# Gathering expert rows in four column quarters and turning them on VectorE in a mixture-of-experts layer

### What does this kernel compute?

```python
def _L0_xattn_ref(x1, x2, ...):            # fake-quantised (8 bit) product
    return jnp.matmul(fake_quant(x1), fake_quant(x2))

def _L0_ffn_ref(x, W_gate, b_gate, W_e, b_e):
    logits = x @ W_gate + b_gate
    _, top_idx = jax.lax.top_k(logits, 2)
    y_all = jax.nn.relu(jnp.einsum('bsd,edh->bseh', x, W_e) + b_e)
    y = jnp.take_along_axis(y_all, top_idx[..., None], axis=2)
    return y.mean(axis=2)

# x (2,512,1024), ctx (2,1024,1024), W_e (8,1024,1024), b_e (8,1024), float32
x = x + jnp.tanh(g_xattn[0]) * _L0_xattn_ref(_layernorm(x), ctx, ...)
x = x + jnp.tanh(g_ffn[0]) * _L0_ffn_ref(_layernorm(x), W_gate, b_gate, W_e, b_e)
```

### What was edited?

Weights reach the kernel in another row order, set when the inputs are laid out: partition 32q + f of an expert now holds rows 256q + 32k + f for k from 0 to 7, contiguous in DRAM. The gather of a slot becomes four, b from 0 to 3, of 128 pieces of 1 KB: in gather b, partition 32q + r receives quarter q of token 32b + r. One VectorE transpose, which turns 32x32 blocks in place, then writes the rows' turned form into PSUM. The quarter indices are made by four small matmuls with a spread matrix. GpSimd does not wait for its own scatter; it waits for the one before just ahead of issuing a scatter. The low parts of the first two weight chunks of expert 0 are made before routing ends, and the last two stores of x are issued by GpSimd.

```diff
-    w_t = W_e.rearrange("e (k p) h -> p e k h", p=P)
+    w_t = W_e.rearrange("e p k h -> p e k h")
+    NQ = 4
+    QD = D // NQ
+    QP = P // NQ
+    y_quarters = y_dram.rearrange("t (q d) -> (t q) d", q=NQ)
...
             for i in range(2, NT):
                 add_rowsum(i)
+            for i in (NT - 2, NT - 1):
+                pool.wait_ge(s_oa, i + 1)
+                pool.dma_start(out_t[i], xt[:, i, :]).then_inc(s_sc, 16)
...
-                pool.tensor_copy(gidx[:, q:q + 1], idx[:, bass.ds(col, 1)]).then_inc(s_pool, 1)
+                pool.tensor_copy(gidx[:, q, :], qidx[:, bass.ds(col, 1), :].rearrange("p c b -> p (c b)")).then_inc(s_pool, 1)
                 pool.wait_ge(s_pool, step)
                 settle(pool)
-                pool.indirect_dma_start(out=y_rows[q][:, :], out_offset=None, in_=y_dram[:, :],
-                                        in_offset=bass.IndirectOffsetOnAxis(ap=gidx[:, q:q + 1], axis=0)
-                                        ).then_inc(s_g[q], 16)
+                for b in range(NQ):
+                    pool.indirect_dma_start(out=y_rows[q][:, b * QD:(b + 1) * QD], out_offset=None, in_=y_quarters[:, :],
+                                            in_offset=bass.IndirectOffsetOnAxis(ap=gidx[:, q, b:b + 1], axis=0)
+                                            ).then_inc(s_g[q], 16)
...
                 pool.wait_ge(s_pool, slot * 2 + 4)
+                pool.wait_ge(s_sc, slot * 16 + 32)
+                settle(pool)
                 pool.wait_ge(s_post, slot + 1)
                 settle(pool)
                 pool.indirect_dma_start(out=out_rows[:, :], ...).then_inc(s_sc, 16)
-                pool.wait_ge(s_sc, slot * 16 + 16)
-                pool.sem_inc(s_resf, 1)
...
+            split_lo(0, 1, slice(0, CW))              # VectorE, after x_new(4)
...
+            split_lo(1, 2, slice(CW, 2 * CW))         # VectorE, after stats(1, 6, 5)
...
+            dve.wait_ge(s_spread, 1)
+            dve.tensor_scalar(qidx[:, 0:E * SPE, :].rearrange("p c b -> p b c"), ps_r.rearrange("p (b c) -> p b c", b=NQ),
+                              float(NQ), quarter[:, :], ALU.mult, ALU.add).then_inc(s_qidx, 1)
...
+            def turn_rows(q, n_gathers):
+
+                dve.wait_ge(s_g[q], n_gathers * (16 * NQ))
+                settle(dve)
+                dve.transpose(ps_y[:, :, :].rearrange("p k (b r) -> p k b r", b=NQ),
+                              y_rows[q][:, :].rearrange("p (b k r) -> p k b r", b=NQ, k=KT)).then_inc(s_tp, 1)
+
...
             def step(slot, q, turn):                  # VectorE
                 nxt = entry(dve, NXT, slot, E - 1)
-                with dve.If(nxt > 0):
-                    split_lo(0, nxt * NCH + 1, bass.ds((nxt & 1) * WSZ, CW))
                 dve.wait_ge(s_eh, slot + 2)
                 evacuate_lo(1 - q)
+                dve.wait_ge(s_el, slot + 2)
+                turn_rows(q, turn + 2)
                 with dve.If(nxt > 0):
-                    for c in range(1, NCH):
+                    for c in range(NCH):
                         split_lo(c, nxt * NCH + c + 1, bass.ds((nxt & 1) * WSZ + c * CW, CW))
...
-                dve.wait_ge(s_resf, slot + 1)
+                dve.wait_ge(s_sc, slot * 16 + 16)
...
-            keep_clock(14, ps[0][:, 512:1024])
-
-            def transpose_slot(q):
-                for k in range(KT):
-                    last = pe.transpose(ps_y[:, k, :], y_rows[q][:, k * P:(k + 1) * P], ident_f[:, :])
-                last.then_inc(s_tp, 1)
+            keep_clock(4, ps[0][:, 512:1024])
+            pe.wait_ge(s_abs, 1)
+            for b in range(NQ):
+                last = pe.matmul(ps_r[:, b * E * SPE:(b + 1) * E * SPE], spread[:, b, :], tok_abs[:, :], start=True, stop=True)
+            last.then_inc(s_spread, 1)
+            keep_clock(30, ps[0][:, 512:1024])
...
-                    if k == CK:
-                        pe.wait_ge(s_g[1 - q], turn * 16 + (16 if q == 0 else 32))
-                        transpose_slot(1 - q)
```

More of the change, by code:

```diff
@@ L79, in flamingo_gated_moe @@
         cs = at("cs", [P, B, D], bf16, YT + 12 * KB)
-        u8x = sb("u8x", [P, 2, D], u8)
+        u8x = at("u8x", [P, 2, D], u8, WLO + 14 * KB)
         u8c = at("u8c", [P, 4, D], u8, RES)
@@ L108, in dv @@
             return drv[:, c:c + 1]
-        fill = at("fill", [P, 512], bf16, YT + 11 * KB)
+        fill = sb("fill", [P, 512], bf16)
         eps = sb("eps", [P, 1], f32)
@@ L130, in flamingo_gated_moe @@
         sv = at("sv", [P, 6, NS], f32, RES + 5 * KB)
-        tokens = sb("tokens", [P, 2, E * SPE], f32)
+        tokens = sb("tokens", [P, E * SPE], f32)
+        tok_abs = sb("tok_abs", [P, E * SPE], f16)
+        spread = at("spread", [P, NQ, P], f16, YT + 8 * KB + 768)
+        quarter = sb("quarter", [P, 1], f32)
         svi = sb("svi", [P, NS], u8)
@@ L134, in flamingo_gated_moe @@
         EXPERT, WOFF, NXT, COL, BAS = 0, NS, 2 * NS, 3 * NS, 4 * NS
-        idx = sb("idx", [P, (E + 1) * SPE], u32)
+        idx = sb("idx", [P, E * SPE], u32)
         weight = sb("weight", [P, E * SPE], f32)
-        gidx = sb("gidx", [P, 2], u32)
+        qidx = sb("qidx", [P, (E + 1) * SPE, NQ], u32)
+        gidx = sb("gidx", [P, 2, NQ], u32)
         sidx = sb("sidx", [P, 2], u32)
@@ L151, in flamingo_gated_moe @@
         ps_i = ps[1][:, 0:E * SPE]
+        ps_r = ps[1][:, 512:512 + NQ * E * SPE]
         rows_in = (ps_s[:, 0:TPB], ps[1][:, 512:512 + TPB])
@@ L205, in flamingo_gated_moe @@
         s_idx_ps = sem("indices_in_psum")
+        s_abs = sem("token_numbers_ready")
+        s_spread = sem("token_numbers_spread")
         s_idx = sem("indices_ready")
+        s_qidx = sem("quarter_indices_ready")
         s_col = sem("columns_ready")
@@ L218, in flamingo_gated_moe @@
         s_post = sem("slot_result_ready")
-        s_resf = sem("slot_result_free")
         s_sc = sem("slot_scattered")
@@ L336, in _ @@
                 store_y(i)
-            for i in range(TPB, NT):
+            for i in range(TPB, NT - 2):
                 store_x_new(i)
@@ L342, in _ @@
             for q in range(2):
-                sp.wait_ge(s_g[q], 16)
+                sp.wait_ge(s_g[q], 16 * NQ)
             with sp.Fori(1, E) as n:
@@ L374, in _ @@
             pool.memset(sel[:, NT, :], 0.0)
-            pool.memset(idx[:, E * SPE:], 0)
+            pool.memset(qidx[:, E * SPE:, :], 0)
             pool.iota(iota_f[:, :], [[1, 32]], base=0, channel_multiplier=0, allow_small_or_imprecise_dtypes=True)
@@ L391, in _ @@
             pool.wait_ge(s_cstep, 2)
+            pool.tensor_copy(spread[:, :, :].rearrange("p b (q r) -> p b q r", q=NQ),
+                             ident_b[:, :].rearrange("p (b r) -> p b r", b=NQ).unsqueeze(2).to_broadcast([P, NQ, NQ, QP]))
             pool.affine_select(out=pick[:, :], in_=pick[:, :], compare_op=ALU.not_equal, fill=1.0,
@@ L433, in _ @@
                 add_rowsum(i)
+            for i in (NT - 2, NT - 1):
+                pool.wait_ge(s_oa, i + 1)
+                pool.dma_start(out_t[i], xt[:, i, :]).then_inc(s_sc, 16)
             def gather(slot, q, step):
                 col = entry(pool, COL, slot, (E + 1) * SPE - 1)
-                pool.tensor_copy(gidx[:, q:q + 1], idx[:, bass.ds(col, 1)]).then_inc(s_pool, 1)
+                pool.tensor_copy(gidx[:, q, :], qidx[:, bass.ds(col, 1), :].rearrange("p c b -> p (c b)")).then_inc(s_pool, 1)
                 pool.wait_ge(s_pool, step)
                 settle(pool)
-                pool.indirect_dma_start(out=y_rows[q][:, :], out_offset=None, in_=y_dram[:, :],
-                                        in_offset=bass.IndirectOffsetOnAxis(ap=gidx[:, q:q + 1], axis=0)
-                                        ).then_inc(s_g[q], 16)
+                for b in range(NQ):
+                    pool.indirect_dma_start(out=y_rows[q][:, b * QD:(b + 1) * QD], out_offset=None, in_=y_quarters[:, :],
+                                            in_offset=bass.IndirectOffsetOnAxis(ap=gidx[:, q, b:b + 1], axis=0)
+                                            ).then_inc(s_g[q], 16)
             for q in range(2):
                 pool.wait_ge(s_ys[q], 16 * NT // 2)
-            pool.wait_ge(s_idx, 1)
-            pool.indirect_dma_start(out=y_rows[0][:, :], out_offset=None, in_=y_dram[:, :],
-                                    in_offset=bass.IndirectOffsetOnAxis(ap=idx[:, 0:1], axis=0)).then_inc(s_g[0], 16)
+            pool.wait_ge(s_qidx, 1)
+            for b in range(NQ):
+                pool.indirect_dma_start(out=y_rows[0][:, b * QD:(b + 1) * QD], out_offset=None, in_=y_quarters[:, :],
+                                        in_offset=bass.IndirectOffsetOnAxis(ap=qidx[:, 0, b:b + 1], axis=0)
+                                        ).then_inc(s_g[0], 16)
             pool.wait_ge(s_col, 1)
@@ L453, in _ @@
             gather(2, 0, 2)
-            pool.wait_ge(s_oi, 16 * NT)
-            pool.sem_inc(s_resf, 2)
+            pool.wait_ge(s_oi, 16 * (NT - 2))
```

(51 more changed lines are left out.)

### What did one profiled run look like?

How to read it: one execution, slowest core, us unless ns; L and a number is a source line. 1 busy time by engine, 2 the same in 40 slices (tenths; PEclk the granted TensorE clock), 3 DMA queues, 4 the chain that set the end, 5 groups by cost and what they waited for, 6 DMA issues and landing times.

```text
span 394.9 us, 6926 instructions
## 1 busy us (share of the span) xinstructions
PE 338.8 (86%) x1755; PEld 258.5 (65%) x1756; DVE 227.0 (57%) x321; ACT 130.0 (33%) x109; POOL 121.8 (31%) x136
## 2 busy tenths in 40 slices
PE   4768879999885999998788499999999989999910
PEld 1323455777734888887666388888888878888800
DVE  3898985858888853689358122953329234931220
ACT  3966863551102611565143101711126114401100
POOL 3643443000423413325134123512227022533330
PEclk9699998995566999999999699999999999999975
DMA  7999493311647994599959755695558956444443
GB/s 243 412 403 332 183 385 145 138 53 56 234 148 268 412 348 94 110 338 414 348 127 351 214 106 106 229 348 113 106 106 290 294 106 159 89 91 100 100 100 53
DMA packets 23004, 81.46 MB, mean 206 GB/s; under 512 B 3152, under 2 KB 3152, under 8 KB 22992
## 3 DMA queue, kind: packets, MB, share of 16 engines
q1 hardware_dynamic: 16656, 58.76, 39.5%
q0 software_dynamic: 6192, 22.55, 25.7%
q10 hardware_dynamic: 144, 0.01, 0.0%
HBM read 62.43 MB, written 18.87 MB: 206 GB/s over the span
## 4 chain that ended last, share of the span: by engine, by line
DMA 39%; issue 14%; POOLq 6%; POOL 5%; DVE 3%; DVEq 1%; ACT 0%; SPq 0%; ACTq 0%
DMA out_dram<-res,sidx 37%; POOLq L276 4%; DMA stage<-in_L_ffn_W_e_dram 2%; POOL sidx L461 2%; DVE w_lo L926 2%; POOL gidx L438 1%; POOL y_rows L441 1%; DVEq L276 1%; ACT w_hi L610 0%; POOL out_dram L465 0%; POOLq L269 0%; DVE res L956 0%; POOLq L271 0%; POOLq L461 0%; POOLq L438 0%
## 5 line engine op out<-in xcount | busy, mean ns | idle before, releaser
L1193 PE MATMUL ps<-w_hi,yT_hi 128*128 x320 | 101.9, 400 | 4.4 <-DVE yT_lo L920 4.4
L1193 PE MATMUL ps<-w_lo,yT_hi 128*128 x320 | 99.6, 393 | 0.0
L1193 PE MATMUL ps<-w_hi,yT_lo 128*128 x320 | 99.1, 391 | 0.0
L926 DVE TENSOR_TENSOR w_lo<-stage,w_hi 128x2048 f32 (+1 forms) x32 | 72.2, 2288 | 11.2 <-ACT w_hi L610 8.2
L610 ACT ACTIVATE w_hi<-stage 128x2048 f32 x28 | 52.5, 1912 | 56.0 <-PE ps L1193 32.4
L956 DVE TENSOR_TENSOR res<-ps,bias 128x1024 f32<-128x1024 f32 x20 | 24.4, 1222 | 80.1 <-PE ps L1193 78.0
L1193 PEld LDWEIGHTS ps<-w_hi,yT_hi 128*128 128x128 f32 x320 | 59.3, 191 | 15.6 <-issue 4.6
L1193 PEld LDWEIGHTS ps<-w_lo,yT_hi 128*128 128x128 f32 x320 | 60.9, 190 | 13.0
L1193 PEld LDWEIGHTS ps<-w_hi,yT_lo 128*128 128x128 f32 x320 | 60.4, 189 | 12.9
L597 ACT ACTIVATE yT_hi<-ps_y 128x1024 fp32r<-128x1024 f32 x21 | 21.6, 1027 | 139.7 <-PE ps_y L1170 139.6
L438 POOL COPY gidx<-idx 128x1 uint32 x22 | 10.0, 452 | 139.5 <-issue 118.4
(11 more groups left out here) (156 smaller groups left out, 274.7 us busy)
## 6 DMA issues: line engine op xcount, KB each, us to landing
stage<-in_L_ffn_W_e_dram SPq DMA_DIRECT2D x32, 1024.0 KB, 9.2
stage<-in_ctx_dram SPq DMA_DIRECT2D x16, 512.0 KB, 11.4
xt<-in_x_dram SPq DMA_DIRECT2D x8, 512.0 KB, 11.2
y_scratch<-y SPq DMA_DIRECT2D x8, 512.0 KB, 3.3
out_dram<-xt SPq DMA_DIRECT2D x8, 512.0 KB, 3.0
bias<-in_L_ffn_b_e_dram SPq DMA_DIRECT2D x8, 512.0 KB, 4.7
y_rows<-y_scratch,gidx POOLq DMA_INDIRECT x22, 4.4
out_dram<-res,sidx POOLq DMA_INDIRECT x20, 6.4
```

The source lines that it names most:

```text
L926: dve.tensor_tensor(w_lo[:, dst], stage[:, CK * c:CK * (c + 1), :].rearrange("p k h -> p (k h)"), w_hi[:, dst].bitcast(f32), ALU.subtract) ...
L1193: last = pe.matmul(ps[q][:, h * 512:(h + 1) * 512], lhs[q][:, k, :], w[:, bass.ds(woff + k * D + h * 512, 512)], start=(k == 0 and lhs is ...
```

### What were the times without the change?

| what | before |
|---|---|
| median of 3 runs | 393.33 us |
| profiled execution, span | 394.9 us |
| TensorE matmul busy | 338.8 us (86%) |
| VectorE busy | 227.0 us (57%) |
| ScalarE busy | 130.0 us (33%) |
| GpSimd busy | 121.8 us (31%) |
| TensorE transposes of gathered rows (`ps_y<-ident_f,y_rows`), 168 | 22.9 us |
| VectorE low parts of weights (`w_lo<-stage,w_hi`), 32 | 72.2 us, 2288 ns each |
| last slot's result read by VectorE from | 376.5 us |
| chain that ended last, scatter `out_dram<-res,sidx` | 37% of the span |

### Faster or slower?

Change in run time: -5.6%.

The changed kernel takes 372.84 us (median of 4 runs, 370.92 to 373.03) against 394.61 us for the kernel before in the same comparison: a ratio of 0.9436, 95% interval 0.9373 to 0.95. The spans of the profiled executions are 371.0 and 394.9 us.

What follows compares the result with a forecast made beforehand. The prediction took TensorE to bound the kernel from its first slot, with GpSimd holding back the end. Sum: 393.3 - 17 (transposes) - 6 (waits) - 4 (tail) = 366 us, range 352 to 384 us.

Steps and rivals of the forecast that it cites:

- The waits: TensorE's waits for gathered rows: 6 of 13.3 us were to go, the rest to stay since weights fill the DMA.
- the tail: End of the kernel, where GpSimd waits for each scatter to land: to shorten by about 4 us.
- TensorE's transposes: Eight transposes per slot taken off TensorE: 20 x 0.85 = 17 us were to go.
- VectorE's pass: VectorE gains a pass of about 1.2 us per slot, made one slot earlier than needed.
- GpSimd's loop: GpSimd, not waiting out the scatter, issues four gathers at 1.0 us each: loop about 8.6 us, below TensorE's 10.9.
- The way to the other side: Beside VectorE's splits, gathers average 2.2 us: GpSimd's loop 13.4 us, end 405 us; chance of over 1% slower 0.05.
- The start: Before the first slot: two chunks' low parts (4.5 us) move earlier, but four gathers and indices come first; counted 0.

### Why the number was right and its main reason was not

The forecast of 366 us with a range of 352 to 384 held 372.84 us, but the gain comes from another part of the change than was said.

**The main cause is GpSimd's order.** GpSimd no longer waits for its own scatter to land before it issues the next gather. With this order alone (two stores of x moved to GpSimd with it), transposes and 4 KB gathers untouched, the kernel took 375.54 us, 0.9572 of the time before (0.9529 to 0.9615), where the whole change gives 0.9436: 4.3 of the 5.6 per cent. With two more parts beside it, the low parts of two weight chunks made before routing ends and weights read in pieces of 8 KB, it took 373.97 us (0.9506), and the interval of this overlaps with that of the whole change. And the changed kernel with the wait for the own scatter put back took 458.82 us (one run), so that without the order the rest is a loss.

**The waits (6 of TensorE's 13.3 us of waits for gathered rows were to go).** This is the term that was sized too small. Before, GpSimd sat behind its own scatter until it landed, and issued the next gather only then. GpSimd's timeline of the kernel before while weights load, and the places where TensorE stood in this stretch:

```profile
186.24 3.08 POOL L465 DMA_INDIRECT out_dram<-res,sidx  x1 [0.92 <-POOL sidx L461]
198.27 0.19 POOL L438 COPY gidx<-idx 128x1 uint32 x1 [8.96 <-issue]
199.27 1.00 POOL L441 DMA_INDIRECT y_rows<-y_scratch,gidx  x1 [0.81 <-POOL gidx L438]
...
190.03 1.09 PE L1170 MATMUL ps_y<-ident_f,y_rows 128*128 128x128 f32 x8 [3.47 <-DMA y_rows<-y_scratch,gidx]
203.58 1.09 PE L1170 MATMUL ps_y<-ident_f,y_rows 128*128 128x128 f32 x8 [1.54 <-DMA y_rows<-y_scratch,gidx]
222.68 1.97 PE L1170 MATMUL ps_y<-ident_f,y_rows 128*128 128x128 f32 x8 [7.10 <-DMA y_rows<-y_scratch,gidx]
```

A scatter issued at 186.24 us held the next index copy until 198.27 us, and the gather behind it was issued at 199.27 us; TensorE stood 3.5, 1.5 and 7.1 us in three slots. The forecast put the other 7 us or so of the waits down to the DMA engines being full of weights, and let them stay. With the order alone all 13.3 us went, with the same weight loads. What GpSimd sat out was longer beside the loads: the index copy came 12.0 us after the start of the scatter here, and 7.2 us after it in a quiet stretch (372.77 to 379.98 us). The profiled span fell by 22.7 us: 13.3 us of waits, 5.1 us in the tail, 1.7 us from an earlier first slot, and 2.6 us by which the slots ran closer to their pace. For these the forecast had no term: of the 253.8 us from the first slot to the last result before, 20 slots of 11.8 us and the waits make 249.3 us, and 4.5 us were left over; with the order alone 1.9 us are. The stretch of 200 to 225 us, which had a granted clock of 0.88 before, has 1.00.

**TensorE's transposes (17 us were to go).** This step failed as a term of the total, not in its length. In the last 14 slots of the changed kernel a slot takes 155.7 / 14 = 11.1 us, against 11.8 us. With the order alone and seven of eight transposes left out, nobody doing their work, the kernel took 361.36 us, 14.2 us less than with all of them. The changed kernel stands only 2.7 us below the order alone by the medians (1.4 per cent, about 5 us, by the ratios). In the two traces the last result is read at 357.70 and 358.93 us: the last 14 slots gain 14 x 11.8 - 155.7 = 9.5 us, the first six lose about 6 us (78.7 us from 123.22 to 201.96 us, against 6 x 11.8 us and the 1.9 us by which the order alone runs over its pace), and the first slot starts 2.2 us later.

**VectorE's pass ("one slot earlier than needed").** The forecast put its wait at nothing, and here lies most of what ate the rest. The pass has the length expected, 1.26 us. But it is one more place in an in-order queue, and it waits for a DMA. While two experts' weights loaded, VectorE stood 8.21 us before one turn, and four low parts of weights (8.85 us) and the next slot's low rows came behind it; TensorE then stood 5.94 us and ran at a lower granted clock for a while (0.86 from 150 to 175 us). With the low parts put ahead of the turn, and nothing else changed, the kernel took 364.99 us, 7.9 us less (2.6 per cent, about 10 us, by the ratios). That this order of VectorE's work was a price is shown; 3.6 us remain to the kernel that has the order alone and one transpose of eight, and how much of them is due to the four gathers, and how much to the later start, stays open.

**GpSimd's loop (8.6 us) and the tail (4 us).** Both held: 9.0 us in a quiet stretch, and a tail of 13.3 us against 18.4 us, 5.1 us less. The way to the other side, four gathers of 2.2 us on average, did not come: the 88 issues for all slots but the first took 1.26 us on average. **The start (0)** held too, as a balance: 123.22 us against 122.74 us, where the order alone starts at 121.06 us.

So the sum came out by luck: one term too large (17 us, worth 1 to 5 us behind the order) stood beside terms too small (10 us for waits and tail; the order alone brought 22.6 us by the medians, 4.3 per cent or 17 us by the ratios).

### What carries over to other kernels?

When the chain that ended last runs through one engine's wait for its own DMA, take that wait away first and count the other parts of a change only from there: here the kernel with four gathers in place of one was about 60 us slower than the kernel before while that wait stood (458.82 us), and about 22 us faster without it (372.84 us). Work moved to an engine that is idle half the time is free only if its place in that engine's queue is: put what waits for a DMA behind what is ready and is needed soon. And a time that fits is no proof of the reasons; a run of one part alone tests them.

### What was not expected of the hardware?

In this kernel a wait cost more than its length. After 5.94 us without work TensorE's pairs of matmuls took 1.05 us and not 0.61 us, and the stretch of 25 us behind it, with a granted clock of 0.86, lost about 2.8 us beyond its idle time.

GpSimd's issues of an indirect DMA take about twice as long when they begin while VectorE makes low parts of weights (2.27 us each, two inputs in SBUF). GpSimd's timeline of the changed kernel beside four low parts, which start at 212.68, 214.87, 217.06 and 219.25 us:

```profile
212.74 3.08 POOL L458 DMA_INDIRECT y_rows<-y_scratch,gidx  x1 [0.80 <-POOL gidx L454]
216.12 1.84 POOL L458 DMA_INDIRECT y_rows<-y_scratch,gidx  x1 [0.31 <-issue]
218.27 1.89 POOL L458 DMA_INDIRECT y_rows<-y_scratch,gidx  x1 [0.30 <-issue]
220.46 1.89 POOL L458 DMA_INDIRECT y_rows<-y_scratch,gidx  x1 [0.30 <-issue]
```

In quiet stretches the same issue takes 0.95 us; each of the four here ends 0.8 to 0.9 us after the low part in which it began (the last at 222.35 us, after 221.5 us). An issue that began at 288.45 us, before a low part at 289.04 us, took its usual 1.00 us. The Trainium skill, page "SBUF — State Buffer", section "SBUF: two separate sides", says that VectorE and GpSimd share a pair of SBUF ports under an exclusive lock, which a VectorE operation with two SBUF inputs holds for its whole length against a GpSimd operation that reads SBUF. The trace agrees on GpSimd's side: an issue of 0.95 us takes 1.84 to 3.08 us and ends only behind the operation in which it began. It does not show the lock itself, nor a low part that an issue held up: all 32 of them took 2.26 to 2.29 us.
